# Operands moved from SBUF to PSUM in VectorE's side work of a graph network, and the weighting of source blocks moved to ScalarE

## What was changed

- `rank`: the second operand of the scan (not needed for its value: the running sum is never below it) becomes a column of zeros in PSUM.
- `settle`: per turn, 6 operations over 128x832 elements and 2 small ones become 16 fused operations over 128x104 elements with an accumulated output (thresholds from PSUM), and one small one.
- `nears`: a tensor-scalar comparison with a lane in SBUF becomes a tensor-tensor comparison with that lane broadcast from PSUM.
- `locate`: `inside`, `since` and `aside` live in PSUM.
- the weighting of the block one-hots by the edge weight goes from one VectorE operation a half to 8 ScalarE activations a half, between ScalarE's tags.

```diff
+        near_lane = IOTA[:, THRESHOLDS + BUCKETS:THRESHOLDS + BUCKETS + 1]
+        inside, since, aside = (
+            IOTA[:, THRESHOLDS + BUCKETS + 1 + n * RING:THRESHOLDS + BUCKETS + 1 + (n + 1) * RING] for n in range(3))
...
@@ ScalarE, tags, for each q of 4
                             act.activation(scat[:, 4 * q:4 * q + 4, D + 1], dstT[:, four], ACT.Copy).then_inc(tagged[q], 1)
+                            if q % 2:
+                                weigh_blocks(q // 2, k, i)
+
+                    def weigh_blocks(h, k, i):
+                        act.wait_ge(blocks_set[h], k + 1)
+                        for t in range(HALF):
+                            e = i * RING + HALF * h + t
+                            last = act.activation(block_hot[:, h, t, 1, :], block_hot[:, h, t, 0, :], ACT.Copy,
+                                                  scale=wgtT[:, e:e + 1])
+                        last.then_inc(hot_ready[h], 1)
@@ rank
-                        nc.vector.tensor_tensor_scan(run[0:BUCKETS, h * half:(h + 1) * half], hot, hot,
+                        nc.vector.tensor_tensor_scan(run[0:BUCKETS, h * half:(h + 1) * half], hot,
+                                                     IOTA[0:BUCKETS, KEYS:KEYS + 1].broadcast_to([BUCKETS, half]),
                                                      run[0:BUCKETS, last:last + 1], ALU.add, ALU.max).then_inc(rank_step, 1)
@@ settle
-                    each = [D, HALF, BUCKETS]
-                    for h in range(2):
-                        at = bass.ds(i * RING + HALF * h, HALF)
-                        nc.vector.tensor_tensor(before[:, :, :], IOTA[:, THRESHOLDS:THRESHOLDS + BUCKETS].unsqueeze(1).broadcast_to(each),
-                                                srcT[:, at].unsqueeze(2).broadcast_to(each), ALU.is_le).then_inc(settle_step, 1)
-                        dve.wait_ge(settle_step, i * 8 + (4 * h + 1))
-                        nc.vector.tensor_tensor(before[:, :, :], before[:, :, :], below[:, :].unsqueeze(1).broadcast_to(each),
-                                                ALU.mult).then_inc(settle_step, 1)
-                        dve.wait_ge(settle_step, i * 8 + (4 * h + 2))
-                        nc.vector.tensor_reduce(starts_of[:, HALF * h:HALF * (h + 1)], before[:, :, :], AX.X,
-                                                ALU.add).then_inc(settle_step, 1)
...
+                    for t in range(RING):
+                        if t >= HALF:
+                            dve.wait_ge(settle_step, done + (t - HALF + 1))
+                        nc.vector.scalar_tensor_tensor(before[:, t % HALF, :], IOTA[:, THRESHOLDS:THRESHOLDS + BUCKETS],
+                                                       srcT[:, bass.ds(i * RING + t, 1)], below[:, :], ALU.is_le, ALU.mult,
+                                                       accum_out=starts_of[:, t:t + 1]).then_inc(settle_step, 1)
@@ nears
-                    nc.vector.tensor_scalar(nearT[h], near_off[:, h, :], near_lane[0:WIN, 0:1], None,
+                    nc.vector.tensor_tensor(nearT[h], near_off[:, h, :], near_lane[0:WIN, 0:1].broadcast_to([WIN, HALF * D]),
                                             ALU.is_equal).then_inc(near_ready[h], 1)
@@ source_hots
-                                            block_of[:, HALF * h:HALF * (h + 1)].unsqueeze(2).broadcast_to(each), ALU.is_equal).then_inc(blocks_set, 1)
-                    dve.wait_ge(blocks_set, k * 2 + (h + 1))
-                    nc.vector.tensor_tensor(block_hot[:, h, :, 1, :], block_hot[:, h, :, 0, :],
-                                            wgtT[:, eight].unsqueeze(2).broadcast_to(each), ALU.mult).then_inc(hot_ready[h], 1)
+                                            block_of[:, HALF * h:HALF * (h + 1)].unsqueeze(2).broadcast_to(each), ALU.is_equal).then_inc(blocks_set[h], 1)
```

More of the change, by code:

```diff
@@ L245, in build @@
         unused_i = sb("unused_i", [128, 4], I32)
-        near_lane = sb("near_lane", [128, 1])
         edge_of = sb("edge_of", [128, GROUPS])
@@ L295, in build @@
         block_i = sb("block_i", [D, RING], I32)
-        inside, since, away, block_of, lane_of, aside = (sb(name, [D, RING]) for name in
-                                                         ("inside", "since", "away", "block_of", "lane_of", "aside"))
+        away, block_of, lane_of = (sb(name, [D, RING]) for name in ("away", "block_of", "lane_of"))
         gone = sb("gone", [D, 1])
@@ L369, in build @@
         counts_closed, share_set = sem("counts_closed"), sem("share_set")
-        group_step, groups_reset, blocks_set = sem("group_step"), sem("groups_reset"), sem("blocks_set")
+        group_step, groups_reset = sem("group_step"), sem("groups_reset")
+        blocks_set = [sem(f"blocks_set{h}") for h in range(2)]
         flats_step, settle_step = sem("flats_step"), sem("settle_step")
@@ L1225, in settle @@
                 def settle(i):
-                    each = [D, HALF, BUCKETS]
-                    for h in range(2):
-                        at = bass.ds(i * RING + HALF * h, HALF)
-                        nc.vector.tensor_tensor(before[:, :, :], IOTA[:, THRESHOLDS:THRESHOLDS + BUCKETS].unsqueeze(1).broadcast_to(each),
-                                                srcT[:, at].unsqueeze(2).broadcast_to(each), ALU.is_le).then_inc(settle_step, 1)
-                        dve.wait_ge(settle_step, i * 8 + (4 * h + 1))
-                        nc.vector.tensor_tensor(before[:, :, :], before[:, :, :], below[:, :].unsqueeze(1).broadcast_to(each),
-                                                ALU.mult).then_inc(settle_step, 1)
-                        dve.wait_ge(settle_step, i * 8 + (4 * h + 2))
-                        nc.vector.tensor_reduce(starts_of[:, HALF * h:HALF * (h + 1)], before[:, :, :], AX.X,
-                                                ALU.add).then_inc(settle_step, 1)
-                        dve.wait_ge(settle_step, i * 8 + (4 * h + 3))
-                        nc.vector.scalar_tensor_tensor(posT[:, at], starts_of[:, HALF * h:HALF * (h + 1)], -1.0, posT[:, at],
-                                                       ALU.add, ALU.add).then_inc(settle_step, 1)
+                    done = dve.snap(i * (RING + 1))
+                    for t in range(RING):
[4 more added lines that the diff above has]
+                                                       accum_out=starts_of[:, t:t + 1]).then_inc(settle_step, 1)
+                    dve.wait_ge(settle_step, done + RING)
+                    at = bass.ds(i * RING, RING)
+                    nc.vector.scalar_tensor_tensor(posT[:, at], starts_of[:, :], -1.0, posT[:, at],
+                                                   ALU.add, ALU.add).then_inc(settle_step, 1)
+                    dve.wait_ge(settle_step, done + (RING + 1))
                 def destinations():
@@ L1296, in source_hots @@
                     each = [D, HALF, BLOCKS_OF]
-                    eight = bass.ds(i * RING + HALF * h, HALF)
                     nc.vector.tensor_tensor(block_hot[:, h, :, 0, :],
                                             IOTA[:, NATURAL:NATURAL + BLOCKS_OF].unsqueeze(1).broadcast_to(each),
-                                            block_of[:, HALF * h:HALF * (h + 1)].unsqueeze(2).broadcast_to(each), ALU.is_equal).then_inc(blocks_set, 1)
-                    dve.wait_ge(blocks_set, k * 2 + (h + 1))
-                    nc.vector.tensor_tensor(block_hot[:, h, :, 1, :], block_hot[:, h, :, 0, :],
-                                            wgtT[:, eight].unsqueeze(2).broadcast_to(each), ALU.mult).then_inc(hot_ready[h], 1)
+                                            block_of[:, HALF * h:HALF * (h + 1)].unsqueeze(2).broadcast_to(each), ALU.is_equal).then_inc(blocks_set[h], 1)
                 def scales(h, i, k):
```

## The computation

```python
# relational layer (x5): W_r are given, or mixed from bases
agg = segment_sum(h[src] @ W[etype], dst, N);  h = relu(agg + h @ loopw + b) (+ residuals)
# mean layer (x2): here dst gathers rows and source indices collect them
row, col = src, dst
agg = segment_sum(x[col] * edge_weight[:, None], row, N)
deg = clip(segment_sum(edge_weight, row, N), 1.0)
x = layernorm(x + concat([x, agg / deg]) @ W.T + b)
```

## Baseline

| what | us |
|---|---|
| time, median of 3 runs | 9341.2 (9329.31 to 9343.47) |
| the profiled execution: time, span | 9335.61, 9333.8 |
| busy: PE, DVE, ACT, POOL | 4960.6, 3384.9, 795.8, 5781.9 |
| layers 0 and 1 (ranking), layer 2 (settling) | about 0 to 2560, 2560 to 3900 |
| layer 3's scatter pass | about 3900 to 5200 |
| layers 4 and 5 (relational, no side work), the sweeps of layers 3 and 6 | the rest |

### Its profile

One profiled execution on the slowest core, in us unless ns is written; L12 is line 12 of the kernel. 1 busy time (PEld: TensorE's weight loads), 2 busy tenths in 40 slices (PEclk: granted clock), 3 DMA queues, 4 the chain that ended last, 5 costly groups with the idle time before them and its releaser, 6 DMA issues. The chain is left out here.

```text
span 9333.8 us, 103222 instructions
## 1 busy us (share of the span) xinstructions
PE 4960.6 (53%) x25966; PEld 4569.6 (49%) x25967; DVE 3384.9 (36%) x9384; ACT 795.8 (9%) x1790; POOL 5781.9 (62%) x6265
## 2 busy tenths in 40 slices
PE   5656666656554445465666674544555445433333
PEld 5555655555544444455555674444444444433233
DVE  4334343433445555533343572222222222212112
ACT  1111110111110111100000000011110111100000
POOL 5666656666656666566666426666656666566666
PEclk7666676666677777655555687777777777655555
DMA  3222222222211111111111451111111111111111
GB/s 92 61 61 63 61 61 59 63 61 61 63 49 44 46 47 46 45 52 53 52 53 53 119 171 44 46 46 47 46 45 44 46 47 46 45 46 48 49 48 48
DMA packets 324368, 531.03 MB, mean 57 GB/s; under 512 B 116073, under 2 KB 179734, under 8 KB 323926
## 3 DMA queue, kind: packets, MB, share of 16 engines
q0 software_dynamic: 186496, 383.17, 15.7%
q1 hardware_dynamic: 89185, 119.37, 4.5%
q10 hardware_dynamic: 48500, 26.51, 0.9%
HBM read 448.44 MB, written 80.14 MB: 57 GB/s over the span
## 5 line engine op out<-in xcount | busy, mean ns | idle before, releaser
L608 POOL DMA_INDIRECT ring<-h_table,edges_i x3328 | 3251.1, 977 | 1885.0 <-issue 1033.3
L1176 DVE TENSOR_TENSOR acc<-msg,acc 128x16 f32 x4160 | 727.1, 175 | 3600.8 <-remote 1668.7
L884 PE MATMUL msg<-work,mix_w 128*128 128x128 f32 x4992 | 1019.0, 387 | 1278.5 <-ACT work L687 920.2
L877 PE MATMUL sum<-onehot,ring 128*128 128x128 f32 x8320 | 1423.9, 329 | 417.6 <-issue 371.8
L884 PEld LDWEIGHTS msg<-work,mix_w 128*128 128x128 f32 x4992 | 941.4, 290 | 1356.5 <-issue 1131.7
L877 PEld LDWEIGHTS sum<-onehot,ring 128*128 128x128 f32 x8320 | 1329.0, 243 | 481.4 <-issue 457.7
L884 PE MATMUL msg<-work,rel_w 128*128 128x128 f32 x3328 | 752.7, 417 | 1242.1 <-ACT work L687 825.7
L884 PEld LDWEIGHTS msg<-work,rel_w 128*128 128x128 f32 x3328 | 697.7, 319 | 1281.5 <-issue 1121.6
L559 POOL DMA_INDIRECT sorted_rows<-ring,pos_i x832 | 828.2, 995 | 530.2 <-issue 415.3
L608 POOL DMA_INDIRECT ring<-in_x_dram,edges_i x832 | 831.6, 999 | 475.8 <-issue 258.0
L591 POOL DMA_INDIRECT ring<-h_table,pos_i x832 | 792.6, 953 | 434.4 <-issue 269.5
(11 more groups left out here) (198 smaller groups left out, 3815.4 us busy)
## 6 DMA issues: line engine op xcount, KB each, us to landing
ring<-sorted_rows SPq DMA_DIRECT2D x208, 260.0 KB, 3.1
ring<-h_table,edges_i POOLq DMA_INDIRECT x3328
edges_i<-bucket_flat SPq DMA_DIRECT2D x208, 208.0 KB
h_table<-rows ACTq DMA_DIRECT2D x78, 256.0 KB
ring<-in_x_dram,edges_i POOLq DMA_INDIRECT x832
ring<-h_table SPq DMA_DIRECT2D x832, 8.0 KB
sorted_rows<-ring,pos_i POOLq DMA_INDIRECT x832
ring<-h_table,pos_i POOLq DMA_INDIRECT x832
```

The lines of the kernel that those rows point to most:

```text
L608: nc.gpsimd.indirect_dma_start(out=rows_in[:, s, :], out_offset=None, in_=rows_of[:, :], in_offset=bass.IndirectOffsetOnAxis(ap=srcT_i[:, ...
L877: last = nc.tensor.matmul(SUM[q % 2][:, t * KEYS:(t + 1) * KEYS], rows_in[:, 4 * q + t, :], onehot[:, 4 * q + t, :], start=True, stop=True)
L884: last = nc.tensor.matmul(MSG[h][:, 0:HALF * WIN], W[:, n, :], sums[:, h, n, :, :].rearrange("p t v -> p (t v)"), start=(n == 0), stop=(n ...
L1176: nc.vector.tensor_tensor(acc[:, at], MSG[h][:, s * WIN:(s + 1) * WIN], acc[:, at], ALU.add).then_inc(added, 1)
```

## Timing with the edit

New time over old: 1.0044, so close to no change.

The changed kernel takes 9377.0 us (median; 9369.4 to 9385.0) against 9334.1 us for the kernel before (9324.9 to 9343.5) on the same chip: ratio 1.0044, 95% interval 1.0033 to 1.0055. It is slower by some 43 us, where a gain of 51 us had been forecast.

The account below looks back on a forecast made before the run. GpSimd's transfers were taken to set most of the pace where the change acts. From 9341 us, 36 us (ranking), 5 us (settling) and 10 us (scatter pass) came off, giving 9290 us, with a range of 9215 to 9350 us.

Parts of the forecast that it names:

- The step that failed first: Where the change acts: GpSimd sets most of the pace, 16 transfers with gaps filling 20 us of a turn.
- The stall: GpSimd's transfers: VectorE operations with all operands in SBUF hold them up, 0.7 and 0.9 us a turn in ranking and settling.
- That the stall is worth time in the ranking (-36 us): Ranking: the stall shows in the pace almost whole; 0.35 us x 104 turns saved, -36 us.
- Settling (-5 us): Settling: waiting absorbs the stall, so even two or three microseconds less on VectorE a turn count only -5 us.
- Scatter pass (-10 us): Scatter pass: VectorE comes out even, ScalarE has slack; half the stall gives 0.2 us x 52, -10 us.
- the rival: Scatter pass: eight activations hand weighted blocks over 1 us later, delaying the next expansion; +52 us, 9393 us; slower 0.12.

## Review

### Why the prediction was wrong

A gain of 51 us was forecast: 36 us in the ranking, 5 us in the settling and 10 us in the scatter pass, all from shorter transfers on GpSimd. The changed kernel is 43 us slower (ratio 1.0044) for two causes of about 22 us each, both shown by putting one part back: `settle` in its old form alone gave 9355 us instead of 9377 us, and so did the weighting of the block one-hots put back on VectorE alone. In the last session the changed kernel was 56 us slower than the kernel before (ratio 1.0065). The old `settle` with half of the weighting put back took only 5 us off the whole time there, though its settling layer was 16 us shorter; the size of that loss is less sure than its sign. The step that failed first is the one that read the pace of the kernel from the length of GpSimd's transfers.

**The stall, rightly seen.** The prediction said that VectorE operations with all operands in SBUF hold up GpSimd's transfers. With operands in PSUM the transfers went from 1007 to 957 ns in the settling stretch and from 997 to 980 ns in the ranking one. In the scatter pass their mean fell to 971 ns, and was 988 ns with the comparison of `nears` alone back in its SBUF form. The 0.4 us a turn that the prediction gave this stall fits (16 transfers of 24 ns). The Trainium skill, SBUF — State Buffer, section "Who interferes with whom", has a tensor-scalar operation in its two-port mode hold the ports that it shares with GpSimd; the trace agrees in that, as far as the tensor-scalar comparison of 766 ns lengthens transfers and the tensor-tensor one of 1199 ns does not.

**That the stall is worth time in the ranking (-36 us): wrong.** The reasoning was that a ranking turn is 24.9 us against 24.05 us without side work and that the difference is nearly the 0.7 us of stall. With nothing but the scan's operand moved to PSUM, the transfers fell to 980 and 978 ns and the kernel took 9335.7 us against 9331.7 us (ratio 1.0003, 0.9994 to 1.0012). Two numbers of like size were taken for cause and effect. GpSimd had 361 us of idle time per 1000 us in that stretch; some 190 us are the 0.30 us between transfers, and TensorE ended 120.5 us. Shorter transfers only turned into longer waits:

```profile
L608 POOL DMA_INDIRECT ring<-h_table,edges_i x642 | 640.0, 997 | 361.0 <-issue 182.6 <-PE sum L877 120.5 <-remote 57.9
L610 POOL DMA_INDIRECT ring<-h_table,edges_i x644 | 631.1, 980 | 369.1 <-issue 182.4 <-PE sum L889 107.9 <-remote 78.8
```

These are the kernel before and the changed one between 1400 and 2400 us (busy and mean ns, then idle time before the transfers): 9 us less busy, 8 us more idle. What makes a ranking turn longer than one without side work was not tried.

**Settling (-5 us): wrong in sign.** That the stall was absorbed there was right. But the prediction took for granted that 16 short fused operations in place of six wide ones leave VectorE two to three microseconds a turn, and put no price on their number. The engine's busy time in the layer did fall, from 647 to 550 us, and the block of `settle` (from its first operation to its last) was 5.9 us in the median turn instead of 6.8 us. In ten turns of 52 it lasted 14 us, and the mean rose from 6.85 to 7.5 us. One such block (start, duration, and in brackets the idle time before it):

```profile
3483.65 0.33 DVE L1245 SCALAR_TENSOR_TENSOR run<-iota_ps,srcT,below 128x104 f32<-128x104 f32 x1
3483.90 0.08 DVE L1245 DVE_READ_ACCUMULATOR run<-iota_ps,srcT,below 128x1 f32 x1
3485.02 0.33 DVE L1245 SCALAR_TENSOR_TENSOR run<-iota_ps,srcT,below 128x104 f32<-128x104 f32 x1 [1.03 <-issue]
3485.27 0.08 DVE L1245 DVE_READ_ACCUMULATOR run<-iota_ps,srcT,below 128x1 f32 x1
3485.76 0.33 DVE L1245 SCALAR_TENSOR_TENSOR run<-iota_ps,srcT,below 128x104 f32<-128x104 f32 x1 [0.41 <-issue]
3486.01 0.08 DVE L1245 DVE_READ_ACCUMULATOR run<-iota_ps,srcT,below 128x1 f32 x1
3487.18 0.33 DVE L1245 SCALAR_TENSOR_TENSOR run<-iota_ps,srcT,below 128x104 f32<-128x104 f32 x1 [1.08 <-DVE run L1245]
```

The operations stay at 0.33 us, and a microsecond lies between them. What fills it is the engine's queue; the same line's records in the whole layer (min/median/max in ns; DVEq is VectorE's queue):

```profile
L1245 DVE SCALAR_TENSOR_TENSOR run<-iota_ps,srcT,below x832: 314/322/331, 2676.3 to 3936.3; 128x104 f32<-128x104 f32 x167
L1245 DVE DVE_READ_ACCUMULATOR run<-iota_ps,srcT,below x832: 77/83/94, 2676.6 to 3936.5; 128x1 f32 x167
L1245 DVEq FUSED_REGOPS  x728: 2/57/1419, 2675.3 to 3935.0; - x182
L1245 DVEq ALU_OP  x104: 3/40/709, 2677.1 to 3934.3; - x104
```

A register operation takes 0.05 us in the median, but there are spells in which each takes 0.70 us; they are in the trace of before too. A lower clock of TensorE is not the cause: with the old settle put back the granted clock of the layer was 0.72, as in the changed kernel, and the layer 20 us shorter. The old settle put 18 entries a turn into the queue, the new one 60 (each fused operation brings a register operation for its address, a read of the accumulator, and from the ninth on a wait), so a spell that meets it costs 8 us instead of little. That entries alone can do it is shown: 42 semaphore increments a turn added to the old settle, with the same engine work, made the kernel 72 us slower (ratio 1.0072). That is three times the 22 us of the changed kernel for the same number of entries, so the price of one depends on its kind or place, and how much of the 22 us the fused operations themselves bring is open. Feeding the fused operations from a fixed tile (40 entries) gave 7 of 16 us back, and nine turns of 52 still took over 10 us. The Trainium skill, VectorE: DVE Perf Modes, section "Two Vector instructions with no wait between them", says that an operation which writes out its accumulator is two instructions; the trace agrees, with 832 reads beside 832 operations.

**Scatter pass (-10 us): wrong in sign, right in the rival.** The term took half the removed stall (0.2 us a turn) for gain, on the same reading as in the ranking, and called ScalarE's slack enough. The strongest way to be slower had named the right part: eight activations in place of one product hand the weighted blocks to TensorE later. They do, 1.97 us behind the block one-hots instead of 0.63 us (means of 52 turns), but this cost 22 us and not the 52 us that it was sized at, and not as it was argued. The prediction saw the harm in the next turn's expansion, which comes behind the second half. With the second half alone on ScalarE the pass got 16 us shorter than in the changed kernel (1352.5 us instead of 1368.2); with the first half alone it was only 0.7 us shorter, and 3 us in a second kernel of that kind.

In the trace the place is the fourth quarter of the turn. `scales` of quarter 4 starts 4.0 to 4.5 us after that of quarter 3 in all six profiles with the first half weighted on ScalarE (means of 52 turns), 2.65 us with only the second half there, 3.15 us with neither, and 2.7 us in the kernel before. TensorE's records show the matmuls of that quarter done at nearly the same time with the first half and with the second half alone on ScalarE, 3.3 and 3.5 us after the first half's block one-hots; yet VectorE starts more than 2 us behind them in 58% of the turns instead of 12%. It is not VectorE that is late: wherever the trace has the rise of TensorE's semaphore, VectorE starts 0.13 us behind it. Nor is it the clock: during these matmuls it stood at its lower level, 1.2 GHz, in every turn of every profile, and over the whole pass it was 0.54 with either half alone on ScalarE. In TensorE's program the matmuls that take the first half's weighted blocks come right behind those of quarter 4. Why the signal ahead of them comes late is not settled, as the ends of matmuls are modelled. That the first half's weighting on ScalarE is the cause is shown; the path by which it is, is not.

**The size of the range.** The rival had a chance of 0.12 and the range ended at 9350 us, 27 us below the time. Both parts that made the kernel slower were additions: work moved to more, smaller instructions. The sum counted what they took off VectorE's busy time and priced nothing for their number. The chance of 0.12 for slower rested on the rival in the scatter pass alone; a loss in the settling had none.

### What to carry to other kernels

An engine's busy time is not what its queue needs: before one wide operation is split into many with register-held addresses, accumulator reads and waits, count the queue entries a turn, since here 42 more of them on VectorE cost 72 us with no work behind them, and 22 us in the fused form, with less work on the engine. Look at the longest turns and not only at the mean. A stall on GpSimd, which still waited for other engines in its turns, was worth nothing that could be measured; a likeness between a stall and a difference in pace should be tried by removing the stall alone. When a product moves to an engine with slack, ask what is waiting for it, and try each half by itself: here the half that looked harmless carried the cost.

### What the runs showed that was not expected

VectorE's queue has spells in which register operations and semaphore increments take 0.70 us each instead of 0.02 to 0.05 us. In the settling layer 138 queue entries took over 0.5 us before the change and 234 after it (loads of registers from memory, which take 0.6 us anyway, left out), and 342 with the added semaphore increments. They fall on different turns in each run (the first long blocks in turns 2, 8, 16, 21 in one, 2, 14, 24, 25 in another), and not just on the turns behind a loop's entry. What sets them off was not tried. The queue that moves instructions is no match in time: it moved 32 packets in that layer after the change and 15 before, but only 5 of the 32 started within 4 us ahead of a spell of three or more such entries or within one, though these stretches cover 31% of the layer.

The kernel before took 9332, 9233 and 9241 us beside the three groups of runs, in separate sessions; that is 1% for the same program, more than the effect under study. Layers were compared only where both kernels had run at the same level.
